# First loads and the time-step computation moved into the first B/C block of a fused transformer kernel

### What is the reference?

```python
proj = x @ in_proj_w.T
gate, hbc, dt = jnp.split(proj, [I, I + CD], axis=-1)
...
hbc = jax.nn.silu(jnp.transpose(conv + conv_b[None, :, None], (0, 2, 1)))
hs, B, C = jnp.split(hbc, [I, I + G * N], axis=-1)
A = -jnp.exp(A_log.astype(jnp.float32))
dt = jax.nn.softplus(dt.astype(jnp.float32) + dt_bias)
...
A_bt = A * dt
...
A_cum = jnp.cumsum(Ac, axis=-1)
Lmat = jnp.exp(segsum(Ac))
Y_diag = jnp.einsum('bclhn,bcshn,bhcls,bcshd->bclhd', Cc, Bc, Lmat, Xc)
```

### What does the change do?

The setup block and the time-step block are gone. What they did is handed as a set of callbacks to the B/C block of the first half, and each engine calls its part at a fixed turn t of the 16 pairs. The x columns come in four loads, each with a semaphore of its own; the first B/C weights are issued ahead of them, the x rows behind them. The time steps are laid out as four quarters of 512 rows on 4 x 32 = 128 partitions, and turned to rows in two sets of four transposes. The crossed product has one PSUM buffer for each sequence of a pair where it had two. The loops over groups are unrolled. The four quarters of the running sums are stored by four DMAs at the end of SyncE's program.

```diff
+        self.ahead.update({"dt_" + name: ctx.enter_context(nc.semaphore("dt_" + name)) for name in
+                           ("rows", "loaded", "filled", "product", "biased", "softplus", "acted", "summed", "turned",
+                            "taken", "stored")})
+        self.cols = [ctx.enter_context(nc.semaphore(f"cols{q}")) for q in range(NP)]
...
-def setup_stage(nc, a, r):
...
-        mamba_dt(nc, a, r, cum_rows, dtc)
         for half in range(2):
-            mamba_bc(nc, a, r, half, cb)
+            with ExitStack() as held:
+                aside = mamba_start(nc, a, r, held, cum_rows, dtc) if half == 0 else None
+                mamba_bc(nc, a, r, half, cb, aside)
             mamba_heads(nc, a, r, half, cum_rows, dtc, cb)
...
-def mamba_dt(nc, a, r, cum_rows, dtc):
...
+def mamba_start(nc, a, r, ctx, cum_rows, dtc):
...
+    QT = T // NP
...
+    ps = ctx.enter_context(nc.psum_tensor("ps_dt", [P, QT], F32))
+    pt = ctx.enter_context(nc.psum_tensor("ps_dtt", [P, QT // P, P], F32))
...
+    PROJECT, BIAS, SOFT, SUM, TURNS, TAKES = 2, 3, 4, 6, (7, 9), (8, 10)
+    def first(sp):
+        for q in range(NP):
+            sp.dma_start(r.xT[:, :, q * QT:(q + 1) * QT],
+                         a["xT"].rearrange("(k p) t -> p k t", p=P)[:, :, q * QT:(q + 1) * QT]).then_inc(r.cols[q], 16)
+            if q == 0:
+                sp.dma_start(wdt[:], a["w_dt"].rearrange("(k p) h -> p k h", p=P)).then_inc(loaded, 16)
+                sp.dma_start(hpar[:], a["dt_par"]).then_inc(loaded, 16)
+        sp.dma_start(r.x[:], a["x"].rearrange("(n p) e -> p n e", p=P)).then_inc(rows, 16)
+    def last(sp):
+        sp.wait_ge(summed, 1)
+        for q in range(NP):
+            sp.dma_start(cum_rows[:, q * QT:(q + 1) * QT], cum[q * H:(q + 1) * H, :]).then_inc(stored, 16)
+        sp.wait_ge(rows, 16)
+        sp.wait_ge(stored, NP * 16)
+    def pool(eng):
+        eng.memset(r.ident[:], 0.0)
+        eng.memset(r.ones[:], 1.0)
+        eng.memset(r.blank[:], 0.0)
+        eng.memset(r.mhalf[:], -0.5).then_inc(filled, 1)
+        eng.wait_ge(filled, 1)
+        eng.iota(r.blank[:, E + NE:E + NE + 1], pattern=[[0, 1]], base=T, channel_multiplier=1,
+                 allow_small_or_imprecise_dtypes=True)
+        eng.affine_select(out=r.ident[:], in_=r.ident[:], compare_op=ALU.not_equal, fill=1.0,
+                          base=0, pattern=[[-1, P]], channel_multiplier=1).then_inc(filled, 1)
+    def tensor(pe, t):
+        if t == PROJECT:
             pe.wait_ge(loaded, 32)
+            for q in range(NP):
+                pe.wait_ge(r.cols[q], 16)
                 for k in range(KE):
+                    mm = pe.matmul(ps[q * H:(q + 1) * H, :], wdt[:, k, :], r.xT[:, k, q * QT:(q + 1) * QT],
                                    start=(k == 0), stop=(k == KE - 1))
             mm.then_inc(prodq, 1)
+        for n, src in enumerate((step, cum)):
+            if t == TURNS[n]:
+                pe.wait_ge(filled, 2)
+                pe.wait_ge(summed, 1)
+                after(pe, taken, n)
+                for i in range(QT // P):
+                    mm = pe.transpose(pt[:, i, :], src[:, i * P:(i + 1) * P], r.ident[:])
+                mm.then_inc(turned, 1)
+    def scalar(act, t):
+        if t == SOFT:
             act.wait_ge(loaded, 32)
             act.activation(aneg[:], hpar[:, 1:2], ACT.Exp).then_inc(acted, 1)
             act.wait_ge(biased, 1)
             act.activation(mag[:], mag[:], ACT.Exp, scale=-1.0)
             act.drain()
             act.activation(mag[:], mag[:], ACT.Ln, bias=1.0).then_inc(softp, 1)
 
+    def vector(dve, t):
+        if t == 0:
             dve.memset(ones[:], 1.0)
+            dve.wait_ge(filled, 2)
+            dve.tensor_copy(r.identb[:], r.ident[:])
+        if t == BIAS:
+            dve.wait_ge(loaded, 32)
             dve.wait_ge(prodq, 1)
+            dve.tensor_scalar(raw[:], ps[:], hpar[:, 0:1], None, ALU.add)
             dve.drain()
             dve.scalar_tensor_tensor(out=mag[:], in0=raw[:], scalar=-1.0, in1=raw[:],
                                      op0=ALU.mult, op1=ALU.max).then_inc(biased, 1)
+        if t == SUM:
             dve.wait_ge(softp, 1)
+            dve.scalar_tensor_tensor(out=step[:], in0=raw[:], scalar=0.0, in1=mag[:],
                                      op0=ALU.max, op1=ALU.add)
             dve.wait_ge(acted, 1)
             dve.drain()
+            dve.tensor_scalar(raw[:], step[:], aneg[:, 0:1], -1.0, ALU.mult, ALU.mult)
             dve.drain()
+            for b in range(QT // S):
+                sc = dve.tensor_tensor_scan(cum[:, b * S:(b + 1) * S], ones[:], raw[:, b * S:(b + 1) * S],
                                             0.0, ALU.mult, ALU.add)
             sc.then_inc(summed, 1)
+        for n in range(2):
+            if t == TAKES[n]:
+                dve.wait_ge(turned, n + 1)
+                src = pt[:].rearrange("p i (q h) -> p i q h", q=NP)
+                for q in range(NP):
+                    own = dtc[:, q * (QT // P):(q + 1) * (QT // P), n * H:(n + 1) * H]
+                    if n == 0:
+                        ins = dve.tensor_scalar(own, src[:, :, q, :], 0.5, None, ALU.mult)
+                    else:
+                        ins = dve.tensor_copy(own, src[:, :, q, :])
+                ins.then_inc(taken, 1)
+    return Aside(first, pool, tensor, scalar, vector, last)
...
-        pcb = [[ctx.enter_context(nc.psum_tensor(f"b{half}_cb{v}{u}", [P, 512], F32)) for u in range(2)] for v in range(2)]
+        pcb = [ctx.enter_context(nc.psum_tensor(f"b{half}_cb{u}", [P, 512], F32)) for u in range(2)]
         loaded = [sem(f"bc_loaded{i}") for i in range(2)]
         masked = sem("bc_mask")
         projected = sem("bc_projected")
...
 
         def rows(s, u):
 
-            return cb[:, bass.ds(s.q * GH + s.g, 1), u, :].rearrange("p a l -> p (a l)")
+            return cb[:, s.q * GH + s.g, u, :]
 
         def loads(eng, s):
             if s.q == 0:
...
 
         @block.sync
         def _(sp):
-            with sp.Fori(0, GH // 2) as g2:
-                for pg in range(2):
-
-                    sp.wait_ge(crossed, LEAD + (g2 * 2 + pg - 1) * (B // 2))
-                    sp.dma_start(w[pg][:], a["w_bc"][half * GH + g2 * 2 + pg]).then_inc(loaded[pg], 16)
-                    sp.dma_start(par[pg][:], a["bc_par"][half * GH + g2 * 2 + pg]).then_inc(loaded[pg], 16)
+            for g in range(GH):
+                after(sp, crossed, LEAD + (g - 1) * NP if g >= 2 else 0)
+                sp.dma_start(w[g % 2][:], a["w_bc"][half * GH + g]).then_inc(loaded[g % 2], 16)
+                sp.dma_start(par[g % 2][:], a["bc_par"][half * GH + g]).then_inc(loaded[g % 2], 16)
+                if aside and g == 0:
+                    aside.first(sp)
+            if aside:
+                aside.last(sp)
 
         @block.gpsimd
         def _(pool):
 
+            if aside:
+                aside.pool(pool)
             pool.memset(mask[:], 1.0).then_inc(masked, 1)
             pool.wait_ge(masked, 1)
             for n, at in enumerate((0, S)):
...
                                    fill=0.0, base=0, pattern=[[1, P]], channel_multiplier=-1).then_inc(masked, 1)
             pool.wait_ge(masked, 3)
 
-            def slot(s):
+            def slot(t, s):
                 pool.wait_ge(kept, LEAD + s[0].n + 1)
                 for u in range(2):
                     pool.tensor_tensor(rows(s[0], u), rows(s[0], u), mask[:], ALU.mult)
-            pair_turns(pool, slot, 0)
+            pair_turns(slot, 0)
 
         @block.tensor
         def _(pe):
...
 
             def project(s):
                 loads(pe, s)
+                if aside and s.g == 0:
+                    pe.wait_ge(r.cols[s.q], 16)
 
                 pe.wait_ge(convolved, LEAD + (s.n - 1) * BC)
                 for c in range(BC):
...
 
             def cross(s):
                 pe.wait_ge(silued, LEAD + (s.n + 1) * BC)
-                pe.wait_ge(kept, LEAD + s.n - 1)
+                pe.wait_ge(kept, LEAD + s.n)
                 bt, ct = bc[s.par]
                 for u in range(2):
-                    pe.matmul(pcb[s.par][u][:, 0:S], bt[:, u, 0:P], ct[:, u, :], start=True, stop=True)
-                    mm = pe.matmul(pcb[s.par][u][:, S:TRI], bt[:, u, P:S], ct[:, u, P:S], start=True, stop=True)
+                    pe.matmul(pcb[u][:, 0:S], bt[:, u, 0:P], ct[:, u, :], start=True, stop=True)
+                    mm = pe.matmul(pcb[u][:, S:TRI], bt[:, u, P:S], ct[:, u, P:S], start=True, stop=True)
                 mm.then_inc(crossed, 1)
 
-            def slot(s):
+            def slot(t, s):
                 if s[2]:
                     project(s[2])
                 if s[0]:
                     cross(s[0])
-            pair_turns(pe, slot, AHEAD)
+                if aside:
+                    aside.tensor(pe, t)
+            pair_turns(slot, AHEAD)
 
         @block.scalar
         def _(act):
...
             def keep(s):
```

(90 more changed lines are left out.)

### What did one profiled run look like?

The page is one execution under the profiler, slowest core; times in us unless marked ns, Lnnn a source line. Parts: engine busy times, 40 slices in busy tenths (PEclk is TensorE's granted clock), DMA queues, the critical chain, the costliest instruction groups (busy, mean ns, idle before and its releaser), DMA issues. The chain is left out here.

```text
span 3169.4 us, 45421 instructions
## 1 busy us (share of the span) xinstructions
PE 2515.6 (79%) x12893; PEld 1567.5 (49%) x12895; DVE 1877.0 (59%) x3887; ACT 1637.9 (52%) x3615; POOL 886.9 (28%) x746
## 2 busy tenths in 40 slices
PE   4799999888999994767669568887587565888883
PEld 2466666555666663444445333332354322555552
DVE  4688888687888877888851367773322531223334
ACT  2577777566777763888951136654255300223331
POOL 0344444333444441000000200000100056444443
PEclk8999999999999996666669769898689777999997
DMA  1122121003221105700010000000100053677875
GB/s 64 54 56 32 61 61 40 8 9 92 41 57 51 41 14 178 250 1 1 1 32 0 19 1 1 1 1 1 24 1 0 1 164 117 151 160 177 175 169 126
DMA packets 127067, 192.63 MB, mean 61 GB/s; under 512 B 17552, under 2 KB 88208, under 8 KB 125584
## 3 DMA queue, kind: packets, MB, share of 16 engines
q1 hardware_dynamic: 83696, 134.71, 14.9%
q0 software_dynamic: 23616, 33.24, 5.9%
q10 hardware_dynamic: 19584, 22.57, 2.6%
HBM read 123.23 MB, written 67.25 MB: 60 GB/s over the span
## 5 line engine op out<-in xcount | busy, mean ns | idle before, releaser
L238 DVE SCALAR_TENSOR_TENSOR h_pre<-h_px,h_par,h_pre 128x510 f32<-128x510 f32 (+2 forms) x384 | 286.2, 745 | 131.4 <-ACT h_pre L679 111.3
L572 POOL TENSOR_TENSOR h_mix<-h_decay,cb 128x768 f32<-128x768 f32 x128 | 235.3, 1839 | 420.9 <-ACT h_decay L660 420.9
L2885 POOL DMA_INDIRECT moe_sums<-ex_y,ex_sidx x132 | 205.5, 1556 | 244.4 <-DVE ex_y L3064 220.8
L604 PE MATMUL h_px<-x_cols,h_w 128*128 128x512 f32 x512 | 246.3, 604 | 21.5 <-DMA h_d<-d_skip 21.5
L609 PE MATMUL h_pz<-x_cols,h_w 128*128 128x512 f32 x512 | 241.4, 594 | 11.6 <-DVE h_gate L718 11.5
L639 PE MATMUL h_po<-h_wo,h_h 128*128 128x256 f32 x1024 | 241.7, 380 | 3.2 <-issue 3.2
L691 ACT ACTIVATE h_xt<-h_pxt,h_sel 128x128 f32<-128x128 f32 x512 | 145.9, 367 | 147.0 <-PE h_pxt L628 147.0
L2937 PE MATMUL ex_pg<-ex_w,ex_xT 128*128 x528 | 193.5, 489 | 21.0 <-ACT ex_xT L2993 7.2
L1246 ACT ACTIVATE xq_ex<-xq_ps,xq_nmax,xq_qs 128x512 f32<-128x512 f32 x256 | 205.3, 846 | 3.3 <-DVE xq_nmax L1302 3.2
L3054 DVE COPY ex_wt<-ex_xg 128x1 f32 x132 | 20.3, 154 | 300.8 <-DMA moe_sums<-ex_y,ex_sidx 271.4
L639 PEld LDWEIGHTS h_po<-h_wo,h_h 128*128 128x128 f32 x1024 | 184.9, 190 | 23.6 <-issue 3.6
(11 more groups left out here) (393 smaller groups left out, 5721.9 us busy)
## 6 DMA issues: line engine op xcount, KB each, us to landing
h_cumb<-cum_rows SPq DMA_DIRECT2D x32, 1024.0 KB, 8.4
moe_tiles<-blank SPq DMA_DIRECT2D x4, 6642.0 KB, 44.1
ex_w<-moe_w SPq DMA_DIRECT2D x64, 352.0 KB
ex_xg<-moe_tiles ACTq DMA_DIRECT2D x136, 162.0 KB, 2.8
ex_wd<-moe_wd SPq DMA_DIRECT2D x64, 176.0 KB
h_w<-w_xg SPq DMA_DIRECT2D x8, 1024.0 KB, 11.1
moe_sums<-blank SPq DMA_DIRECT2D x2, 2176.0 KB, 26.7
h_wo<-w_out SPq DMA_DIRECT2D x8, 512.0 KB, 11.0
```

The source lines that it names most:

```text
L238: ins = dve.scalar_tensor_tensor(out=out[:, :, back:S], in0=src[:, :, 0:S - back], scalar=par[:, at + CK - 1 - back:at + CK - back], in1=o ...
L572: pool.tensor_tensor(mix[j % 2][:], decay[j][:], cbj, ALU.mult).then_inc(matched, 1)
L604: mm = pe.matmul(px[j % 2][:].rearrange("p u l -> p (u l)"), w_in[s.pg][:, k, j, 0, :], r.xT[:, k, s.p * 2 * S:(s.p + 1) * 2 * S], start=( ...
L2885: pool.indirect_dma_start(out=r.sums[i % 2][:, :], out_offset=bass.IndirectOffsetOnAxis(ap=sidx[i][:, 0:1], axis=0), in_=y[i % 2][:], in_o ...
```

### How long did it take before?

| | before |
|---|---|
| time, median of 3 runs | 3177.65 us (3174.64 to 3178.21) |
| span of the profiled execution | 3169.4 us |
| PE (TensorE) busy | 2515.6 us, 79% of the span |
| DVE (VectorE) busy | 1877.0 us, 59% |
| ACT (ScalarE) busy | 1637.9 us, 52% |
| POOL (GpSimd) busy | 886.9 us, 28% |

### What happened to the run time?

About level: a run takes 0.37% less time than it did.

| | before | after |
|---|---|---|
| time, median of 8 runs each | 3175.54 us (3167.74 to 3178.21) | 3162.33 us (3156.67 to 3169.12) |
| span of the profiled execution | 3169.4 us | 3162.2 us |
| PE busy | 2515.6 us, 79% | 2520.8 us, 80% |
| DVE busy | 1877.0 us, 59% | 1868.6 us, 59% |
| ACT busy | 1637.9 us, 52% | 1639.0 us, 52% |

The medians differ by 13.2 us. The ratio is 0.9963 with a 95% interval of 0.9951 to 0.9974, which is a gain of 8 to 16 us. The two profiled executions differ by only 7.2 us, and both lie inside the scatter of their kernels, so the traces are read stage by stage and not by their spans.

What follows compares the result with a forecast made beforehand. TensorE was taken to set the pace in the first B/C block, VectorE's taps nearly as long. 47 us gained less 34 returned is 13, less 2 for slow projections: 3166.5 us, 8 times in 10 between 3155 and 3177.

Steps and rivals of the forecast that it cites:

- The front: Ahead of the first B/C block: first projection starts at 6.5 us instead of 53.28, taking 47 us off the path.
- The time-step product: Turn 3 of the first B/C block: VectorE waits for sixteen records, 7 us; about 13 us lost with the bias.
- The sum of the time steps: Turn 6: VectorE waits 4.5 us for ScalarE behind silu(5) and two table loads, plus 2.5 us for sum and scans.
- The transposes: Turns 8 and 10: VectorE waits for a projection, a cross and four transposes, then takes them, 6.8 us each.
- The clock: TensorE idles four times for about 6 us in the first B/C block; 2 us taken off for slow projections.
- a way to a slower kernel: Clock falls in all four gaps, turn-3 product also slow: 5 us each, 20 in all, about 3185 us; slower-outcome chance 0.10.
- The second product buffer: In the B/C block, giving it up costs nothing, as silu follows the copy on ScalarE anyway.

### Why the prediction came out as it did

The forecast was 3166.5 us, 11 us less, and 3162.33 us was measured, 13.2 less, inside its range. Its mechanism (a large gain at the front, most of it returned by waits that program order makes) is what the runs showed, but that the total came so near was in part luck: in the layer that it speaks of, 4.3 us were left in the trace, and 7.0 by the medians of the two kernels ended after that layer. Terms that were off by 2 to 5 us each partly cancelled, and the other 6 us or so of the measured gain lie in later layers, were not forecast, and are less than what the same later layers differed by in the traces of five kernels (1952.1 to 1961.5 us from the first norm to the last).

**The main cause.** The B/C block starts 45.7 us earlier (7.54 us instead of 53.28), since it no longer waits for 4 MB of loads and the serial time-step chain; VectorE's taps start 44.8 us earlier. Of this, 38.4 us are returned because the time-step work stands too early in VectorE's program: four waits of 7.47, 8.07, 8.82 and 7.88 us, with 5.7 us of work. With the same work called one to four turns later, two of the waits fell to 2.88 and 1.86 us and two vanished, and the kernel took 3128.97 us.

**The front: nearly right.** A first projection at 6.5 us, 47 us earlier, was forecast, and one at 7.54 measured. One more microsecond went because ScalarE's first operation now stands behind a table load of its own, 1.28 us at 11.06, so the first tap came 5.7 us after the first projection instead of 4.8.

**The time-step product: over-sized.** The product of x with the time-step weights was priced at 7 us, as two projections' worth of records one after the other, and what VectorE loses by waiting for it and adding the bias at 13 us. It took 1.94 us; the loss was 7.47 us of waiting and 1.44 of work, 8.9 us. The reason is in the rows of the changed kernel: sixteen records of 598 ns each in 1.9 us of busy time, so they ran beside each other. Before, all four 512-row parts went to the same 32 PSUM partitions, and the sixteen records took 9.25 us (the last ten started 0.43 us apart, and sixteen at that pace are 6.9 us); now each part goes to its own quarter of the 128. The Trainium skill says under "TensorEngine Tiling (Array Packing)", Key Properties, that "Tiles operate independently", and in its Performance Considerations that a stationary side of 32 columns gives four-fold column tiling; four times less than 7 us would be an estimate of 1.75 us by that page, and this trace's 1.94 agrees.

**The sum of the time steps: under-sized.** VectorE's wait for the softplus, which ScalarE computes behind the silu of the pair that VectorE has just convolved, was forecast at 4.5 us; that leaves no room for a silu that starts late. The wait was 8.07 us, and 2.9 of it passed before that silu began: ScalarE had a first step of the next pair and a copy ahead of it, and those waited for TensorE, which was late by a projection of 5.59 us instead of 3.6 after the first of its four idle gaps. From the silu on it took 5.2 us. The two table loads of 1.28 us each were there as forecast. The Trainium skill's page "ScalarE: Activation LUTs", Table sets, names a set that has both exp and ln and so would need one load for the two; here each had its own, and the measurement decides.

**The transposes: under-sized.** For each of the two turns at which VectorE takes transposed time steps, 6.8 us were forecast, wait and work together, and 9.7 and 8.8 measured. VectorE ended pair 7 at 70.20 us, but TensorE began the projection that the transposes stand behind only at 73.64, as the projection before it had taken 6.74 us instead of 3.6; 2.5 us came in the same way at the other turn.

**The clock: under-sized, and not on its own account.** 2 us were taken off for slow projections. In each of the four gaps in which TensorE stood idle for 5.6 to 8.6 us the granted clock fell, and the four projections behind them took 5.59, 6.74, 5.89 and 5.39 us, together 9.2 us more than four of 3.6. For the first three of them that came back as longer waits, as the last two points say. The forecast also named a way to a slower kernel, at about 3185 us; it needed the time-step product at the low clock too, and that ran at a granted clock of 1.00.

**The block's end: not forecast.** From the last tap to the first heads matmul the kernel before took 15.2 us and the changed one 17.4. The clock fell among the last crosses of B with C (granted 0.63 from 124.50 to 132.50 us, where before it was 1.00 in the last 7.2 us of them), and the next stage began later after the last of GpSimd's work: 1.6 us instead of 1.1. So the trace's account closes: 44.8 us at the front, less 38.4 and 2.2, leave the 4.3 read at the first heads matmul, but for rounding.

**The second product buffer: right.** Giving it up was forecast to cost nothing. With only the unrolled loops and one buffer put into the kernel before, its first layer took 1210.71 us beside 1210.58.

### What carries over to other kernels?

Work slipped into another loop costs little by itself and much by where it stands: ahead of each call, ask which item of which engine its operand waits behind, and call it a whole turn or two after that item, since an engine that runs in program order passes every wait on. Shorten a serial chain first (here 128 partitions instead of 32, and loads in parts) and measure it in its own block; that alone gave 3146.66 us against 3174.17 for the kernel before, and it is the bar that an overlap has to clear. When a change of one layer is timed in a kernel of six, time that layer alone too, or the scatter of the others may be read as its gain.

### What did the runs show of the hardware?

Matmuls of 32 stationary columns that go to different quarters of the PSUM partitions ran beside each other: sixteen records in 1.94 us, where they had taken 9.25 us to one quarter, the last ten of them 0.43 us apart. It came out so where the columns of all four quarters were loaded: with the time steps in a block of their own, where TensorE waited for the columns of one quarter after another, twelve such records took 4.60 us. After TensorE had been idle for 5.6 to 8.6 us the next projection ran at a granted clock of 0.53 to 0.67 and took 1.8 to 3.1 us longer. After shorter waits it came out both ways. In the kernel with later turns the projection took 3.70 us after 1.83 us of idling, nearly the usual 3.6, but after 2.40 us the granted clock was 0.51 for 3.4 us, and the next projection took 4.10. Two waits of 2.00 us at the block's end left the clock at 1.00 in the kernel before and saw it at 0.63 in the changed one. And one and the same group of matmuls in an unchanged layer took 1.94 us in one execution and 1.06 in another.
